# Layer 1 attention: the maxima are added by a selector matmul instead of rows of the query stack, and the mask rows are loaded once per buffer

## The chip, the cores and the metric

The kernel runs on all 8 cores of one Trainium2 chip as one program. Two cores share a sequence: each owns half of its tiles. The time is device microseconds of the slowest core.

## What is computed

Two transformer layers, each a layer norm, an attention and a feed-forward part whose results are added to x. Only the attention of layer 1 (L0 in the reference) is touched. It attends within a token, over the 16 heads:

```python
qkv = (x @ W_qkv + b_qkv).reshape(B, S, 16, 48)
q, k, v = qkv[..., :16], qkv[..., 16:32], qkv[..., 32:]
scores = einsum('bshd,bsgd->bshg', q, k) / 4
attn = softmax(scores, axis=-1)          # over the 16 heads g of the same token
context = einsum('bshg,bsgd->bshd', attn, v)
```

Beside it layer 1 has a soft tree over 256 leaves; layer 2 has causal attention over tokens and a mixture of eight experts with two shared ones. Everything is fp32.

## The kernel before

**Tiles.** Each core works on 1024 tokens as 8 tiles (TB) of 128 tokens (P). For the attention of layer 1 a tile is cut into GT = 16 groups of 8 tokens: 8 tokens times 16 heads fill the 128 rows and 128 columns of one matmul. Four groups share a PSUM bank of 128x512; such an event is a quad, and a tile has Q4 = 4 of them.

**Stacks.** A query or key is split into three bf16 parts whose sum is the fp32 value. The parts are stacked along the partitions, 6 products of 16 rows each (ROWS = 96), so that one matmul sums the products of the parts. Behind these rows come MAXR = 3 rows for the maximum and TG = 8 rows for the mask, which puts NEG between heads of different tokens: ROWS_0 = 107 in all. QS0 and KS0 hold them, with two buffers each; tiles 0, 1, 4, 5, 6, 7 use buffer 0 and tiles 2, 3 buffer 1, two tiles side by side in a buffer. Tile 4 thus takes the place of tile 0, 5 of 1, 6 of 4 and 7 of 5. The columns of a group lie 16 elements apart (`quad_columns`), so these matmuls read with a stride.

**Two passes.** `max0` (L1119) makes the scores of a quad, 4 matmuls, and VectorE takes the maximum over the columns (L798). After four quads `neg0` splits the negated maxima of the tile into three bf16 parts, ns0 (128 x 16 groups x 3). `negT0` (L1128) brings them into rows: for each quad 4 matmuls with the identity write 3x512 to PSUM partitions 96 to 98, and ScalarE (L954) copies them into the three maximum rows of QS0, again with a stride. `exp0` (L1135) makes the scores a second time, transposed, from the full stack: the three rows, against rows of ones in KS0, subtract the maximum. ScalarE takes the exponential (L960), `pv0` (L1144) multiplies with the values, ScalarE copies the result (L965) and stores it by DMA; it is loaded back in another order (`cload0`), normalised (`ctx0`) and projected (`out0`, with a bias matmul of two rows, L1072, ahead of the L1068 products).

**Loading the stacks.** `split0` stores the split queries and keys of two tiles (a chunk) to DRAM (L553). `stack0` loads a tile's stack on SP: three DMAs for keys (L525), three for queries (L528) and, last, mask and maximum rows (`load_rows`, L534), 11 rows broadcast over the 16 heads. A tile of a later chunk reloads the rows of QS0, since the maxima overwrote them; those of KS0 are loaded once per place. `max0` waits for all DMAs of its tile.

**Order.** A list of events (`slot(i)`, `orders()`) sets the order on every engine: each engine walks the whole list and runs what belongs to it. Slot i holds max0 of tile i, neg0, exp0 of tile i-1, ctx0 of i-2, the tree, the projections of the next chunk, the values of i+1, pv0 of i-1, cload0, split0, out0 of i-2, and at its end negT0 of tile i, whose four quads are four events. ScalarE, SP and TensorE are strictly in this order. From slot 6 on the experts of layer 2 are spread between the events (BESIDE); what follows are the keys and values of layer 2 and its attention. `share_banks` gives PSUM banks round robin to events that use one, and TensorE waits for the last reader of the bank.

**Constants.** bias_r lies on partitions 0 and 1 only. GpSimd builds the constants at the start, then the leaf probabilities (`grow_tree`).

## Time and profile before

| | before |
|---|---|
| time, 3 runs | 426.42 us (425.85 to 427.29) |
| span of the profiled execution, slowest core (core 5) | 422.8 us |
| own time of the profiled execution | not recorded beside its span |
| spans of the eight cores | 414.1 to 422.8 us |
| mean granted TensorE clock, die 0 and die 1 | 0.865, 0.863 |
| TensorE matmuls busy | 351.0 us (83%) |
| VectorE, ScalarE, GpSimd busy | 239.7 (57%), 238.8 (56%), 111.4 us (26%) |
| chain that ended last | PE 47%, DMA 16%, ACT 12%, DVE 11% |

The span goes from the first to the last instruction of a core. PE is TensorE, PEld its weight loads, DVE VectorE, ACT ScalarE, POOL GpSimd, SP the queue that issues most DMAs. The granted clock is a share of 2.4 GHz; 0.50 is 1.2 GHz. The ends of matmuls are modelled, and matmuls overlap, so that a group's mean is longer than the distance from one start to the next. In a timeline line stand the start, the time from first start to last end, engine, line, operation and count; in brackets the idle time before it and what ended it.

### The profile page before, as it was taken

How to read it: one execution, taken by the hardware profiler on the slowest of the kernel's cores; microseconds unless marked ns; L12 is line 12 of the kernel's file. 1: busy time of each engine (PE TensorE's matmuls, PEld its weight loads, DVE VectorE, ACT ScalarE, POOL GpSimd, SP SyncE). 2: the span in 40 equal slices, each digit the busy share in tenths (PEclk: the TensorE clock that was granted, in tenths of full speed). 3: DMA queues.
4: the chain of work that ended last, by engine and by line, in shares of the span. 5: the costliest groups of instructions: out<-in, count | busy, mean ns of one | idle time of the engine just before them, and what ended most of it. 6: DMA issues, size and time to landing. Idle time of an engine off the chain costs nothing.

```text
span 422.8 us, 6176 instructions; the slowest of 8 cores (414.1 to 422.8 us)
## 1 busy us (share of the span) xinstructions
PE 351.0 (83%) x2220; PEld 242.1 (57%) x2220; DVE 239.7 (57%) x504; ACT 238.8 (56%) x338; POOL 111.4 (26%) x200
## 2 busy tenths in 40 slices
PE   0844977989799849499979999996989898989894
PEld 0832855866486727466757778774656443444353
DVE  2642622665486326148336877925789597979022
ACT  1520778897878795814595435632313566666751
POOL 2222213030434352414414466321325100000000
PEclk9985856596768665779989999998989999999995
DMA  7653478658675946400503423594200550000001
GB/s 185 127 115 97 59 135 172 98 94 170 127 147 120 197 83 151 78 0 20 157 2 125 125 99 96 156 175 165 99 0 0 93 113 37 2 2 0 2 2 51
DMA packets 77873, 38.85 MB, mean 92 GB/s; under 512 B 54293, under 2 KB 72090, under 8 KB 77458
## 3 DMA queue, kind: packets, MB, share of 16 engines
q1 hardware_dynamic: 75474, 34.22, 37.7%
q10 hardware_dynamic: 2304, 4.20, 3.4%
q8 instruction: 18, 0.29, 0.3%
q14 instruction: 13, 0.11, 0.1%
q0 software_dynamic: 64, 0.03, 0.1%
HBM read 29.27 MB, written 9.22 MB: 91 GB/s over the span
## 4 chain that ended last, share of the span: by engine, by line
PE 47%; DMA 16%; ACT 12%; DVE 11%; issue 6%; SPq 5%; POOL 1%; ACTq 0%; POOLq 0%
PE PS L1068 24%; DMA piece<-scr_rows 7%; PE PS L1119 5%; PE PS L1135 4%; ACT piece L954 4%; PE PS L1220 3%; DMA scr_qk<-piece 3%; ACT piece L1048 3%; PE PS L1257 3%; DVE nmp L868 3%; PE PS L1244 2%; DMA piece<-scr_qk 2%; DMA scr_c<-piece 2%; DMA piece<-in_w_qkv 2%; SPq L528 2%
## 5 line engine op out<-in xcount | busy, mean ns | idle before, releaser
L1068 PE MATMUL PS<-xb,piece 128*128 128x512 f32 (+1 forms) x336 | 90.8, 426 | 6.5 <-ACT piece L954 5.4
L1068 PEld LDWEIGHTS PS<-xb,piece 128*128 128x128 f32 x336 | 67.0, 237 | 18.4 <-ACT piece L954 5.5
L954 ACT CAST piece<-PS 3x512 bf16<-3x512 f32 x32 | 71.1, 2570 | 5.6 <-PE PS L1128 5.1
L868 DVE TENSOR_REDUCE nmp<-PS 128x1 f32<-128x512 f32 (+1 forms) x96 | 53.4, 595 | 25.0 <-PE PS L1223 22.8
L1048 ACT ACTIVATE piece<-PS 128x1024 f32<-128x1024 f32 (+3 forms) x64 | 41.9, 706 | 20.8 <-PE PS L1247 12.8
L1119 PE MATMUL PS<-piece,piece 107*128 107x128 bf16 x128 | 31.7, 414 | 23.9 <-DMA piece<-scr_rows 14.1
L798 DVE TENSOR_REDUCE nm<-PS 128x4 f32<-128x512 f32 x32 | 22.1, 692 | 48.4 <-PE PS L1119 48.4
L1068 PE MATMUL PS<-piece,piece 128*128 128x512 f32 (+1 forms) x216 | 46.2, 356 | 0.0
L1135 PE MATMUL PS<-piece,piece 107*128 107x128 bf16 x128 | 33.6, 415 | 6.8 <-ACT piece L954 6.7
L1119 PEld LDWEIGHTS PS<-piece,piece 107*128 107x128 bf16 x128 | 17.9, 147 | 35.5 <-issue 15.5
L1068 PEld LDWEIGHTS PS<-piece,piece 128*128 128x128 f32 x216 | 34.4, 191 | 6.2 <-issue 0.4
L690 POOL TENSOR_TENSOR piece<-piece,piece 128x512 fp32r<-128x512 f32 x20 | 26.8, 1341 | 37.0 <-ACT piece L1014 37.0
L1220 PE MATMUL PS<-piece,piece 103*128 103x512 bf16 (+1 forms) x96 | 31.8, 353 | 5.3 <-issue 3.2
L686 POOL TENSOR_TENSOR piece<-piece,piece 128x512 f32<-128x512 f32 x16 | 22.4, 1400 | 37.7 <-DVE piece L843 37.7
L1009 ACT ACTIVATE piece<-PS 128x512 f32<-128x512 f32 x20 | 12.0, 598 | 34.7 <-PE PS L1068 34.4
L1244 PE MATMUL PS<-piece,piece 103*128 103x512 bf16 (+3 forms) x128 | 28.7, 300 | 1.7 <-ACT piece L1020 1.0
L1135 PEld LDWEIGHTS PS<-piece,piece 107*128 107x128 bf16 x128 | 17.6, 149 | 20.6 <-ACT piece L954 10.9
L703 DVE TENSOR_TENSOR piece<-piece,piece 128x128 fp32r<-128x128 f32 (+3 forms) x26 | 22.4, 886 | 9.3 <-ACT piece L987 7.1
L1257 PE MATMUL PS<-piece,piece 128*32 128x512 f32 (+3 forms) x256 | 24.8, 444 | 0.3 <-ACT piece L1048 0.3
L627 POOL TENSOR_TENSOR rstd<-var,half 128x1 f32<-128x1 f32 (+1 forms) x10 | 6.5, 650 | 67.5 <-DVE var L713 67.5
L1220 PEld LDWEIGHTS PS<-piece,piece 103*128 103x128 bf16 x96 | 9.2, 98 | 26.0 <-DVE nmp L868 11.1
L923 ACT ACTIVATE piece<-PS,bcols 128x256 f32<-128x256 f32 (+1 forms) x32 | 12.4, 481 | 19.2 <-PE PS L1068 19.2
(141 smaller groups left out, 552.9 us busy)
## 6 DMA issues: line engine op xcount, KB each, us to landing
scr_qk<-piece SPq DMA_DIRECT2D x8, 384.0 KB, 4.1
piece<-scr_qk SPq DMA_DIRECT2D x16, 192.0 KB
piece<-in_w_gate SPq DMA_DIRECT2D x10, 256.0 KB, 4.0
piece<-in_w_up SPq DMA_DIRECT2D x10, 256.0 KB, 3.7
piece<-in_w_down SPq DMA_DIRECT2D x10, 256.0 KB, 4.3
piece<-scr_qk SPq DMA_DIRECT2D x16, 128.0 KB
scr_c<-piece ACTq DMA_DIRECT2D x8, 256.0 KB, 5.2
piece<-scr_c SPq DMA_DIRECT2D x8, 256.0 KB, 3.6
```

Source lines behind the costliest of these rows:

```text
L686: G.tensor_tensor(h, h, cb[r % 2], ALU.mult).then_inc(s["hf_ready"], 1)
L690: G.tensor_tensor(HR[n % NHR][:, 1, :], HS[n % NHS], HR[n % NHR][:, 0, :].bitcast(F32), ALU.subtract).then_inc(s["hlow_ready"], 1)
L703: return V.tensor_tensor(to, whole, high.bitcast(F32), ALU.subtract)
L868: V.tensor_reduce(nmp[:, hh, i, part:part + 1], PS[:, BANK[event], 0:a_width(i, part)], AX.X, ALU.max).then_inc(s["a_maxed"], 1)
L954: A.copy(quad_maxima(*divmod(n, Q4)), in_quads(PS[ROWS:ROWS + MAXR, BANK[event], :])).then_inc(s["nr0_ready"], 1)
L1048: A.activation(PT[n % 2][:, 2 * p:2 * p + 2, 0:w], PS[:, 2 * p:2 * p + 2, 0:w], ACT.Exp, scale=SCALE).then_inc(s["p_ready"], 1)
L1068: last = M.matmul(to, left(a, k), right(z, k), start=start and n == 0, stop=stop and n + 1 == len(passes))
L1119: last = M.matmul(PS[:, BANK[event], c * P:(c + 1) * P], quad_columns(QS0, ROWS_0, n, c), quad_columns(KS0, ROWS_0, n, c), start=True, sto ...
L1135: last = M.matmul(PS[:, BANK[event], c * P:(c + 1) * P], quad_columns(KS0, ROWS_0, n, c), quad_columns(QS0, ROWS_0, n, c), start=True, sto ...
L1220: last = M.matmul(PS[:, BANK[event], 0:w], QS[g][0:ROWS_1, hh, i * P:(i + 1) * P], KS[g][0:ROWS_1, hh, part * C:part * C + w], start=True, ...
L1244: last = M.matmul(PS[:, hh, 0:C - q0], KS[g][0:ROWS_1, hh, n * P:(n + 1) * P], QS[g][0:ROWS_1, hh, q0:C], start=True, stop=not own)
L1257: last = M.matmul(PS[32 * hh:32 * hh + 32, CTX_BANK, q0:C], vaug[:, n, g * G4 + hh, :], PT[n % 2][:, hh, 0:C - q0], start=n == 0, stop=n = ...
```

## The change

The maxima no longer go through the query stack. `negT0` is one event per tile: one matmul transposes the 48 columns of ns0 (16 groups x 3 parts) to PSUM partitions 64 to 111, and ScalarE copies 48x128 to nrT, which has two buffers. `exp0` adds them from there: behind each of its 4 matmuls per quad comes a second one into the same PSUM columns, with `pick` as weights, which has ones in the three rows of the group and zeros elsewhere, over the 48 partitions from 64 on. GpSimd builds pick by a memset and two affine selections; it takes the SBUF columns of bias_r, on other partitions. The stacks have 104 rows in place of 107, `load_rows` loads 8 mask rows in place of 11, and only for the first tile in each place (tiles 0 to 3).

```diff
--- before.py
+++ after.py
@@ -56,7 +56,8 @@
 CH = 2
 NCH = TB // CH
 CT_ = CH * P
-ROWS_0 = ROWS + MAXR + TG
+ROWS_0 = ROWS + TG
+MX0, MX = 64, GT * MAXR
 ROWS_1 = ROWS + MAXR + OWN
 
 
@@ -157,7 +158,7 @@
     of("low1", i - 3)
     of("out0", i - 2)
     of("add0", i - 2)
-    of("negT0", i, True)
+    of("negT0", i)
     of("stats1", i - 2)
     of("tree0", i + 1)
     of("vload0", i + 1)
@@ -305,7 +306,9 @@
         wo_r = sb("wo_r", [P, 2, KD, D], F32R)
         rw_r = sb("rw_r", [P, 2, KD, E], F32R)
         rw_s = sb("rw_s", [P, KD, E])
-        bias_r = sb("bias_r", [2, 4 * D], F32R)
+        pick_at = nc.sbuf_base
+        pick = sb("pick", [P, GT, P], BF16)[MX0:MX0 + MX, :, :]
+        bias_r = nc.alloc_sbuf_tensor_at("bias_r", [2, 4 * D], F32R, offset=pick_at)
         BV0, BOUT, BV, BO = 0, D, 2 * D, 3 * D
         ones_r = sb("ones_r", [2, P], F32R)
         bcols = sb("bcols", [P, 4 * KD])
@@ -361,6 +364,7 @@
         XF0 = [take([CH, KD, P]) for _ in range(2)]
         parts0 = [take([CH, 3, KD, P], BF16) for _ in range(2)]
         V0 = [take([GT, 32]) for _ in range(2)]
+        nrT = [take([P], BF16)[MX0:MX0 + MX, :] for _ in range(2)]
         Vt = [take([H, DK]) for _ in range(2)]
         PT0 = [take([Q4, P]) for _ in range(Q4)]
         CA0 = take([H, P // Q4])
@@ -433,14 +437,14 @@
         flat_rows = scr_rows.rearrange("a b -> (a b)")
         K0 = (MAXR + TG) * P
         K1 = (MAXR + OWN) * T
-        rows_k0 = flat_rows[0:K0].rearrange("(r t) -> r t", t=P)
-        rows_q0 = flat_rows[K0:2 * K0].rearrange("(r t) -> r t", t=P)
+        rows_k0 = flat_rows[MAXR * P:K0].rearrange("(r t) -> r t", t=P)
+        rows_q0 = flat_rows[K0 + MAXR * P:2 * K0].rearrange("(r t) -> r t", t=P)
         rows_k1 = flat_rows[2 * K0:2 * K0 + K1].rearrange("(r t) -> r t", t=T)
         rows_q1 = flat_rows[2 * K0 + K1:2 * K0 + K1 + (MAXR + OWN) * C].rearrange("(r t) -> r t", t=C)
 
         s = {name: ctx.enter_context(nc.semaphore(name)) for name in (
 
-            "folds_loaded bcols_loaded x_loaded others_loaded w0_loaded w_loaded rows_stored const_done fold_done high_done low_done "
+            "folds_loaded bcols_loaded x_loaded others_loaded w0_loaded w_loaded rows_stored const_done pick_ready fold_done high_done low_done "
             "rest_done brow_loaded bsum_ready blow_ready bias_ready consts_ready ones_ready raw0 raw1 ehigh_done elow_done "
 
             "d_step p_step "
@@ -474,7 +478,7 @@
 
 
         LAST_IN_PLACE = {j: max((b for b in range(j) if (buffer0(b), b % CH) == (buffer0(j), j % CH)), default=None) for j in range(TB)}
-        STACK_DMAS = [2 * len(RUNS) + 1 + (LAST_IN_PLACE[j] is None) for j in range(TB)]
+        STACK_DMAS = [2 * len(RUNS) + 2 * (LAST_IN_PLACE[j] is None) for j in range(TB)]
 
         def tokens(j, n=P):
 
@@ -484,11 +488,6 @@
 
             j, b = divmod(u, Q4)
             return stack_[buffer0(j)][0:rows_, j % CH, :, :].rearrange("p h (t g) -> p g (h t)", g=GT)[:, Q4 * c + b, :]
-
-        def quad_maxima(j, b):
-
-            to = QS0[buffer0(j)][ROWS:ROWS + MAXR, j % CH, :, :]
-            return to.rearrange("p h (t c b) -> p b c (h t)", c=Q4, b=Q4)[:, b, :, :]
 
         def key_columns(part, half_):
 
@@ -530,8 +529,8 @@
 
             def load_rows(j):
 
-                for dst, src in ((QS0[buffer0(j)], rows_q0), (KS0[buffer0(j)], rows_k0))[:STACK_DMAS[j] - 2 * len(RUNS)]:
-                    sp.dma_start(dst[ROWS:ROWS_0, j % CH, :, :], src.unsqueeze(1).to_broadcast([MAXR + TG, H, P])).then_inc(stack_0[j], 16)
+                for dst, src in ((QS0[buffer0(j)], rows_q0), (KS0[buffer0(j)], rows_k0)):
+                    sp.dma_start(dst[ROWS:ROWS_0, j % CH, :, :], src.unsqueeze(1).to_broadcast([TG, H, P])).then_inc(stack_0[j], 16)
 
             sp.dma_start(xs[:, 0:OWN, :], xv[:, 0:OWN, :]).then_inc(s["x_loaded"], 16)
             sp.dma_start(w0_s, wv(w_qkv)).then_inc(s["w0_loaded"], 16)
@@ -564,7 +563,7 @@
                     for dst, side in ((KS0[buf], 1), (QS0[buf], 0)):
                         part = lambda p, k: scr_qk0[ch, side, j, p:p + k].rearrange("a d h b t -> a d (h b t)")
                         load_runs(dst[:, j, :, :], side == 1, part, stack_0[n])
-                    if ch > 0:
+                    if ch > 0 and LAST_IN_PLACE[n] is None:
                         load_rows(n)
                 elif kind == "vg0":
                     sp.wait_ge(s["v0_ready"], n + 1)
@@ -643,6 +642,14 @@
             step.did(G.affine_select(out=mask_k[:, :], in_=mask_k[:, :], compare_op=ALU.is_ge, fill=NEG,
                                      base=0, pattern=[[1, P]], channel_multiplier=-1))
             G.tensor_scalar(identb[:, :], ident[:, :], 1.0, None, ALU.mult).then_inc(s["const_done"], 1)
+            pool.wait_ge(s["const_done"], 1)
+            step.did(G.memset(pick, 1.0))
+
+            step.did(G.affine_select(out=pick, in_=pick, compare_op=ALU.is_ge, fill=0.0,
+                                     base=0, pattern=[[-MAXR, GT], [0, P]], channel_multiplier=1))
+            G.affine_select(out=pick, in_=pick, compare_op=ALU.is_ge, fill=0.0,
+                            base=MAXR - 1, pattern=[[MAXR, GT], [0, P]], channel_multiplier=-1).then_inc(s["pick_ready"], 1)
+            pool.wait_ge(s["pick_ready"], 1)
 
             def grow_tree(j):
 
@@ -800,7 +807,7 @@
                 elif kind == "neg0":
                     dve.wait_ge(s["m0_maxed"], Q4 * (n + 1))
                     if n >= 1:
-                        dve.wait_ge(s["n0T_done"], Q4 * n)
+                        dve.wait_ge(s["n0T_done"], n)
                     negated_parts(nm0[:, :], nr0[:, :], [ns0[:, :, p] for p in range(MAXR)]).then_inc(s["n0_ready"], 1)
                 elif kind == "ctx0":
                     c_ = cS
@@ -951,7 +958,9 @@
                     A.activation(gates[:, 0:NODE], gates[:, 0:NODE], ACT.Copy, scale=0.5, bias=0.5).then_inc(s["gate_ready"], 1)
                 elif kind == "negT0":
                     act.wait_ge(s["n0T_done"], n + 1)
-                    A.copy(quad_maxima(*divmod(n, Q4)), in_quads(PS[ROWS:ROWS + MAXR, BANK[event], :])).then_inc(s["nr0_ready"], 1)
+                    if n >= 2:
+                        act.wait_ge(s["e0_scored"], Q4 * (n - 1))
+                    A.copy(nrT[n % 2], PS[MX0:MX0 + MX, BANK[event], 0:P]).then_inc(s["nr0_ready"], 1)
                 elif kind == "exp0":
                     j, b = divmod(n, Q4)
                     if j >= 1:
@@ -1123,17 +1132,20 @@
 
                     if n == 0:
                         pe.wait_ge(s["const_done"], 1)
-                    pe.wait_ge(s["n0_ready"], n // Q4 + 1)
+                    pe.wait_ge(s["n0_ready"], n + 1)
+                    M.matmul(PS[MX0:MX0 + MX, BANK[event], 0:P], ns0[:, :, :].rearrange("p g r -> p (g r)"), identb[:, :],
+                             start=True, stop=True).then_inc(s["n0T_done"], 1)
+                elif kind == "exp0":
+
+                    j, b = divmod(n, Q4)
+                    if b == 0:
+                        pe.wait_ge(s["nr0_ready"], j + 1)
+                    if n == 0:
+                        pe.wait_ge(s["pick_ready"], 1)
                     for c in range(Q4):
-                        last = M.matmul(PS[ROWS:ROWS + MAXR, BANK[event], c * P:(c + 1) * P], ns0[:, Q4 * c + n % Q4, :], identb[:, :],
-                                        start=True, stop=True)
-                    last.then_inc(s["n0T_done"], 1)
-                elif kind == "exp0":
-
-                    pe.wait_ge(s["nr0_ready"], n + 1)
-                    for c in range(Q4):
-                        last = M.matmul(PS[:, BANK[event], c * P:(c + 1) * P], quad_columns(KS0, ROWS_0, n, c),
-                                        quad_columns(QS0, ROWS_0, n, c), start=True, stop=True)
+                        to = PS[:, BANK[event], c * P:(c + 1) * P]
+                        M.matmul(to, quad_columns(KS0, ROWS_0, n, c), quad_columns(QS0, ROWS_0, n, c), start=True, stop=False)
+                        last = M.matmul(to, pick[:, Q4 * c + b, :], nrT[j % 2], start=False, stop=True)
                     last.then_inc(s["e0_scored"], 1)
                 elif kind == "pv0":
```

## Rows read from the trace of the kernel before

**Rows 1.** Windows: us, busy PE, PEld, DVE, ACT, POOL, granted clock, DMA share, GB/s.

```profile
49.19:69.92 20.73, 15.48 (x101) 10.80 (x100) 6.46 (x14) 16.52 (x18) 8.37 (x32) 0.65 0.89 160
69.92:90.80 20.88, 19.03 (x132) 15.07 (x133) 14.18 (x27) 18.48 (x27) 0.49 (x1) 0.69 0.53 94
90.80:111.01 20.21, 16.29 (x114) 12.02 (x115) 9.81 (x23) 16.70 (x20) 6.35 (x27) 0.72 0.82 156
111.01:130.08 19.07, 19.07 (x134) 15.30 (x134) 14.06 (x23) 15.36 (x25) 5.89 (x9) 0.67 0.67 128
130.08:154.00 23.92, 16.34 (x112) 11.57 (x111) 9.26 (x22) 21.61 (x21) 12.70 (x35) 0.72 0.63 138
154.00:184.30 30.30, 24.90 (x146) 18.78 (x147) 10.65 (x19) 18.74 (x20) 8.08 (x19) 0.61 0.47 94
184.30:223.00 38.70, 36.44 (x194) 25.23 (x194) 21.45 (x53) 23.18 (x30) 14.17 (x11) 0.94 0.20 54
115.00:119.00 4.00, 4.00 (x19) 2.72 (x18) 3.86 (x8) 3.95 (x5) 1.27 (x1) 0.50 0.71 110
```

**Rows 2.** Waits, 36 to 262 us: us in total, times, longest us.

```profile
PE PS L1119 <- DMA piece<-scr_rows: 14.1, 4, 6.0
PE PS L1135 <- ACT piece L954: 6.7, 7, 1.4
PE PS L1068 <- ACT piece L954: 5.4, 1, 5.4
```

**Rows 3.** Groups by form: busy us, mean ns; idle before, releasers.

```profile
L954 ACT CAST piece<-PS 3x512 bf16<-3x512 f32 x32 | 71.1, 2570 | 5.6 <-PE PS L1128 5.1 <-ACT piece L965 0.4
L1135 PE MATMUL PS<-piece,piece 107*128 107x128 bf16 x128 | 33.6, 415 | 6.8 <-ACT piece L954 6.7
L980 ACT CAST piece<-PS 128x256 fp32r<-128x256 f32 x8 | 3.1, 382 | 0.9 <-PE PS L1151 0.9
```

**Rows 4.** Timeline, the way to the max0 of tile 6.

```profile
126.17 1.08 PE L1144 MATMUL PS<-piece,piece 128*32 128x128 f32 x32
134.00 2.08 SPq L553 DMA_DIRECT2D scr_qk<-piece  x2
145.14 0.47 SPq L534 DMA_DIRECT2D piece<-scr_rows  x1
154.00 3.92 PE L1119 MATMUL PS<-piece,piece 107*128 107x128 bf16 x16 [6.01 <-DMA piece<-scr_rows]
```

**Rows 5.** Timeline of PE, negT0 of tiles 4 and 7.

```profile
129.10 1.06 PE L1128 MATMUL PS<-identb,ns 128*3 128x128 bf16 x16
207.51 0.39 PE L1128 MATMUL PS<-identb,ns 128*3 128x128 bf16 x4
207.82 1.66 PE L1068 MATMUL PS<-xb,piece 128*128 128x512 f32 x6
```

**Rows 6.** Source line L641: ns min/median/max.

```profile
L641 POOL TENSOR_SCALAR_AFFINE_SELECT mask_q<-mask_q x1: 293/293/293, 17.1 to 17.1; 128x128 bf16<-128x128 bf16 x1
```

**Rows 7.** Timeline of PE, layer 2: first and last of eight.

```profile
392.14 0.23 PE L1244 MATMUL PS<-piece,piece 103*128 103x128 bf16 x1
392.56 0.22 PE L1247 MATMUL PS<-mask_k,identb 128*128 128x128 bf16 x1
```

**Rows 8.** Timeline of PE around a bias matmul.

```profile
406.42 0.62 PE L1068 MATMUL PS<-wo_r,piece 128*128 128x256 f32 x3
406.97 0.38 PE L1072 MATMUL PS<-bias_r,ones_r 2*128 2x256 f32 x1
407.28 0.62 PE L1068 MATMUL PS<-wo_r,piece 128*128 128x256 f32 x3
```

**Rows 9.** Source line L1223, 280 to 310 us: ns min/median/max.

```profile
L1223 PE MATMUL PS<-mask_q,identb x10: 219/221/314, 290.3 to 304.0; 128*128 128x128 bf16 x10
```

**Rows 10.** Timeline of PE, the first expert matmuls.

```profile
179.01 5.49 PE L1068 MATMUL PS<-xb,piece 128*128 128x512 f32 x12 [5.40 <-ACT piece L954]
```

**Rows 11.** Timeline of PE, an expert batch in the last slot.

```profile
218.47 2.43 PE L1068 MATMUL PS<-xb,piece 128*128 128x512 f32 x6
```

## The prediction

> **What bounds the kernel now.** I read the page first, then the busy time of each engine slot by slot, then who waited for whom, then single stretches of TensorE's timeline.
>
> Layer 1's attention runs tile by tile. A slot is the time from one tile's first pass (max0) to the next one's; the first, from 38 us, has no idle time, and from 223 us on nothing that the diff touches runs. [Rows 1] gives the seven between: TensorE is busy for 15.48 of 20.73 us, 19.03 of 20.88, 16.29 of 20.21, 19.07 of 19.07, 16.34 of 23.92, 24.90 of 30.30 and 36.44 of 38.70. So TensorE is the engine to count, and 26 us of idle time are what can be won. [Rows 2] names that time: 14.1 us waiting for the last load of the stacks (scr_rows), 6.7 us (exp0) and 5.4 us (the first expert matmuls) waiting for the copy of L954. [Rows 3] shows that copy: 32 times 2.57 us for 3x512 elements, 71 us of ScalarE.
>
> In the order of TensorE two dependencies set each slot's end: its own program, and the way of the stacks. For tile 6 that way is in [rows 4]: pv0 of tile 3 ends at 127.2, the stores of the split queries and keys go out at 134.0, the stack loads end their issue at 145.6 with scr_rows last, and max0 starts at 154.0 after 6.0 us idle. The stores stand on SP behind the load of tile 3's context, so they follow TensorE's pv0.
>
> **What the change removes.** ScalarE: 32 copies of 2.57 us become 8 copies of 48x128. Their shape is not in the trace. [Rows 3] has 0.38 us for a 128x256 copy and 2.57 for a strided one of 3 rows; half the width of the former, written without strides, is nearest: I take 0.3, and 2.6 is the upper end. About 69 us of ScalarE go, but it is not the engine that bounds: of this only TensorE's waits come back.
>
> TensorE: 128 transposing matmuls (L1128) become 8. [Rows 5] has a tile's 16 in 1.06 us, 0.057 each after the first: 15 fewer give 0.85 us a tile. In the last slot they stand in groups among expert matmuls, and a group of 4 takes from 207.51 to 207.82, so the three groups that go, one of them of 8 matmuls, with the change of array shape at their edges, are some 1.3 us.
>
> DMA: tiles 4 to 7 load no mask rows, tiles 0 to 3 load 8 rows in place of 11. The wait is put down to scr_rows because it is queued last; its issue takes 0.47 us [rows 4], and the loads of queries and keys ahead of it are the larger ones. The gain per slot lies between 0 and the mean wait, 14.1 / 4 = 3.5 us. I take 0.5, the length of its issue, which is the nearest row, and 0.3 where only the rows get fewer.
>
> **What it adds.** GpSimd: a fill and two selections over 48x2048 for the selector. The trace has 128x128 selections of 0.29 us [rows 6]; 16 times that is 4.7 us each and the upper end, so at most 11 us, from 19 to 30. The tree for tile 0 starts at 28.5 and its leaves are wanted at 59: hidden, 0 us. The new wait of ScalarE (negT0 of tile n for exp0 of tile n-2) is for matmuls that ended a slot earlier: 0.
>
> TensorE: 128 selector matmuls, one behind each stacked matmul of exp0. This is the term that decides. Their price from below is [rows 7]: eight matmuls of 128x128 bf16 with their own weights, each with nearly the full row count, start 0.06 us apart. But the selector lies on 48 partitions and starts at 64, so it uses part of the array's rows, while the matmuls around it use nearly all. The only matmuls here with few rows are the biases of L1072 (2 rows), and [rows 8] shows what they do: the last of three L1068 is over at 407.04 and L1072 starts at 406.97; that one is over at 407.35 and the next L1068 starts at 407.28. The follower starts 0.07 us before the end of its predecessor, on both sides; in a series of equal shapes they overlap far more (0.06 us apart at 0.22 long, [rows 7]). The array seems to be emptied at each change of shape.
>
> Applied to exp0: a stacked matmul lasts 0.415 us [rows 3], so the selector starts 0.34 behind it; the selector lasts 0.219 as the other 128x128 ones at full clock [rows 7] and up to 0.314 at half clock [rows 9], so the next stacked one starts 0.15 or 0.24 later. A pair costs 0.49 or 0.59 us, where 16 stacked ones in 3.92 us [rows 4] are 0.23 each: 0.26 added at full clock, 0.35 at half clock. The stretches of stacked matmuls run at 0.50 of the clock, as in the last row of [rows 1]. So 16 x 0.35 = 5.6 us a tile there, 4.8 net of the 0.85.
>
> The Trainium skill has rules on both sides. Its page "TensorEngine Tiling (Array Packing)", section "Key Properties", says that changing the tiling mode, and not merely the tile, drains TensorE; 64 rows by 128 columns is one of the modes it lists. For 2 rows the trace agrees (0.31 us from start to start, 0.07 before the end); for 48 rows no row shows it, and by this rule the sum below holds. "TensorE: Matmul & The Clock Gate", section "Why this matters for your kernels", says that a single matmul of 32 rows takes as long as one of 128; read by itself it would make the sum 418, the first rival's.
>
> **The sum.** Starts of max0, each from the one before by TensorE's busy time in the slot plus 4.8, or from the data where that is later:
> - tile 2: before 69.9; data, 0.3 earlier: 69.6 (TensorE is there at 49.2 - 0.9 + 15.5 + 4.8 = 68.6).
> - tile 3: 69.6 + 19.0 + 4.8 = 93.4 (before 90.8).
> - tile 4: 93.4 + 16.3 + 4.8 = 114.5 (before 111.0).
> - tile 5: 114.5 + 19.1 + 4.8 = 138.4 (before 130.1).
> - tile 6: TensorE 138.4 + 16.3 + 4.8 = 159.5; data: pv0 of tile 3 is later by 3.5 + 5.6 = 9.1, less 0.5: 154.0 + 8.6 = 162.6. The stall stays, 3 us of it.
> - tile 7: 162.6 + 24.9 + 4.8, less 2.2: the first expert matmuls no longer wait until 179.0 [rows 10], and in place of 5.49 us at half clock they need twice the 1.66 of a batch of 6 at full clock. 190.1 (before 184.3): +5.8.
> - last slot: the idle 2.3 us go, the two batches after 218 that lost 1.3 us to a half clock (2.43 us [rows 11] where others take 1.66 [rows 5]) recover, negT0 gives 1.3: -4.9. Its 32 selector matmuls at full clock cost 32 x 0.26 = 8.3: +3.4.
>
> Together +9.2 us. All later stages start from here and TensorE bounds them, so the shift stays. The span of the profiled execution is 422.8 us; its own time stands nowhere, the timed runs have a median of 426.4, and the 3.6 us around the span are taken as unchanged. 426.4 + 9.2 = 435.6.
>
> **Rivals.**
> 1. No emptying: the selectors follow at 0.06 us (0.12 at half clock), as in [rows 7]. A slot then adds 1.9 - 0.85 = 1.0; tiles 3, 4 and 6 wait for data at 90.3, 110.5 and 154.9, tile 7 starts at 154.9 + 24.9 + 1.0 - 2.2 = 178.6 (-5.7), the last slot gives -4.9 + 1.9 = -3.0: 417.7 us, faster. For it speaks that the masks of layer 2 are added in just this way at no visible price; against it, [rows 8]. It decides from a price of about 0.17 us per selector at full clock (0.24 at half): below that the change is faster.
> 2. Part of the emptying is hidden, as the strided reads of the stacked matmuls leave the array time: 0.13 and 0.18 us. The same sum gives -3.2 up to tile 7 and -0.7 after it: 422.5.
> 3. The emptied array looks idle and the clock falls in the last slot too. A batch of six takes 2.75 at half clock (half of the 5.49 in [rows 10]) in place of 1.66; eight batches so: +8.7, 444.3. For it: each slot of stacked matmuls alone falls to 0.50. Against: with expert matmuls between, the mean was 0.94 [rows 1].
> 4. The stack loads were paced by their last DMA and each gains the whole 3.5 us. With rival 1 it makes 414; with my forecast only tile 6's 3 us are open to it: 432.6, inside my range.
>
> **How the numbers follow.** The emptying as priced 0.62 (own range 430 to 441), with the clock lost as well 0.12, part of it 0.10, none 0.16. Time: 435.6. The range goes from 421.5 (takes in rival 2) to 445 (rival 3) and leaves out rival 1. Within 0.3% means 425.1 to 427.7, about what a measurement can tell from no change. Slower: 0.60 + 0.12 + 0.03 = 0.75; the same 0.05; faster 0.20.
>
> **What would show it.** In exp0 a tile's 32 matmuls take about 8 to 9.5 us where 16 took 3.9, with selector and stacked matmul starting 0.34 and 0.15 to 0.25 apart; if they take 5 to 6, rival 1 holds and I am wrong in sign. L954 has 8 instructions of about 0.3 us and nobody waits for it. The wait before tile 3 and tile 4 is gone as TensorE comes later, that before tile 6 is about 3 us. The first expert matmuls run at clock 1.0. The granted clock of the last slot below 0.9 would be rival 3. If the starts of max0 are as forecast up to tile 7 but the end is not, the assumption that the shift stays is wrong.

## The result, and the profile after

The changed kernel takes 443.85 us (median of 4 runs, 441.87 to 445.77), the kernel before 426.77 us beside it (4 runs, 425.85 to 427.29). The ratio is 1.041 with a 95% interval of 1.0362 to 1.0458: 4% slower. All ratios and intervals here leave out executions in which the cores of a die were slower at a lower granted clock; medians and ranges hold every execution. The forecast was 435.6 us in a range of 421.5 to 445.0. The sign came out as forecast, and so did the price of a pair of matmuls; the size did not: the time lies 8 us above the forecast, close to what rival 3 gave (444.3). Two steps of the sum failed, the clock in the last slot and GpSimd's work at the start.

The page of the changed kernel's profiled execution (441.87 us, span 440.1 us, core 0). First the busy time of two engines; then the granted clock in 40 slices; then groups: line, engine, operation, count, busy us, mean ns, idle before.

```profile
PE 384.7 (87%) x2228; PEld 247.6 (56%) x2228; DVE 244.5 (56%) x504; ACT 171.6 (39%) x314; POOL 119.8 (27%) x203
PEclk9955856595859585786896999997899999999996
L1147 PE MATMUL PS<-piece,piece 104*128 104x128 bf16 x128 | 55.4, 433 | 0.0
L1148 PE MATMUL PS<-piece,pick 48*128 48x128 bf16 x128 | 35.1, 274 | 0.0
L1148 PEld LDWEIGHTS PS<-piece,pick 48*128 48x128 bf16 x128 | 12.7, 100 | 29.4 <-issue 29.4
```

L1147 is the stacked matmul of exp0 (L1135 before [rows 3]), L1148 the new selector matmul. In exp0 128 matmuls became 256. The last row shows the price in one place: the weight load of the selector stood idle 29.4 us in 128 pieces, 0.23 us each, for nothing but its turn.

Windows of the changed kernel, columns as in [rows 1]: the seven slots, from the max0 of tile 1 to that of tile 7 and on to the end of the last pv0.

```profile
49.91:71.63 21.72, 19.21 (x101) 11.17 (x101) 7.15 (x16) 6.96 (x16) 6.91 (x29) 0.68 0.81 153
71.63:94.68 23.05, 23.05 (x134) 15.23 (x134) 13.03 (x24) 10.89 (x23) 1.47 (x4) 0.63 0.42 75
94.68:115.86 21.18, 21.18 (x117) 13.06 (x116) 9.79 (x24) 6.27 (x15) 4.65 (x17) 0.68 0.68 147
115.86:139.19 23.33, 23.33 (x136) 15.50 (x136) 12.90 (x26) 10.23 (x22) 8.05 (x18) 0.71 0.55 104
139.19:163.11 23.92, 20.68 (x112) 12.35 (x112) 12.15 (x23) 8.95 (x16) 9.69 (x25) 0.71 0.61 141
163.11:186.81 23.70, 23.43 (x135) 15.09 (x136) 10.48 (x19) 5.92 (x14) 7.82 (x18) 0.64 0.45 102
186.81:241.40 54.59, 54.59 (x260) 34.94 (x260) 24.59 (x58) 16.38 (x32) 18.62 (x23) 0.81 0.18 42
```

Against [rows 1], slot by slot: the busy time of the first five grows by 3.7, 4.0, 4.9, 4.3 and 4.3 us (forecast 4.8 each), the idle time shrinks from 5.3, 1.9, 3.9, 0 and 7.6 to 2.5, 0, 0, 0 and 3.2 us. The sixth has less busy time, not more, since its expert matmuls moved behind it. The last row answers to 184.30:223.00, but reaches to the end of the last pv0: 54.59 us without any idle time, and the clock is 0.81 where it was 0.94.

Waits of TensorE in the changed kernel, 36 to 275 us, and below them the source line of ScalarE's copy.

```profile
PE PS L1128 <- DMA piece<-scr_qk: 12.9, 3, 9.3
PE PS L1128 <- DMA piece<-scr_rows: 2.5, 1, 2.5
PE PS L1077 <- DVE piece L847: 1.1, 1, 1.1
L963 ACT CAST piece<-PS x8: 260/260/261, 51.0 to 220.1; 48x128 bf16<-48x128 f32 x8
```

Of the 26 us in [rows 2] the 12.1 us behind L954 are gone, and 14.1 us on scr_rows became 2.5. The 9.3 us of the first row stand ahead of tile 0; what is left between tiles is 6.1 us, 3.2 of it ahead of tile 6, where the forecast had 3. The copy takes 0.26 us (estimate: 0.3); nothing waits for it.

The pairs in exp0, changed kernel, timeline of TensorE (start, length): first at clock 0.5, then at full clock, then a batch of six expert matmuls late in the last slot. PEld is the load of the selector's weights.

```profile
54.55 0.10 PEld L1148 LDWEIGHTS PS<-piece,pick 48*128 48x128 bf16 x1 [0.22 <-issue]
54.55 0.28 PE L1148 MATMUL PS<-piece,pick 48*128 48x128 bf16 x1
54.76 0.43 PE L1147 MATMUL PS<-piece,piece 104*128 104x128 bf16 x1
55.13 0.29 PE L1148 MATMUL PS<-piece,pick 48*128 48x128 bf16 x1
55.35 0.43 PE L1147 MATMUL PS<-piece,piece 104*128 104x128 bf16 x1
...
195.87 0.43 PE L1147 MATMUL PS<-piece,piece 104*128 104x128 bf16 x1
196.24 0.23 PE L1148 MATMUL PS<-piece,pick 48*128 48x128 bf16 x1
196.39 0.43 PE L1147 MATMUL PS<-piece,piece 104*128 104x128 bf16 x1
...
232.94 2.93 PE L1077 MATMUL PS<-xb,piece 128*128 128x512 f32 x6
```

From stacked to selector 0.37 us in both, back 0.22 at half clock and 0.15 at full clock: a pair costs 0.59 and 0.52 us, forecast 0.59 and 0.49. Each matmul starts 0.06 to 0.08 us before the end of the one ahead of it, as the bias matmul does in [rows 8]. In means over the cores the exp0 of a tile takes 9.3 us (forecast 8 to 9.5). The last row is the loss that the sum did not hold: the batch takes 2.93 us where others take 1.66 [rows 5].

To follow the shift through the layer I worked out the start of every max0 as a mean over the eight cores, from the traces of each kernel. In us, difference to before (starts before: 36.9, 48.4, 68.2, 87.7, 108.9, 127.8, 151.1, 180.8; last pv0 224.1; span 418.8):

| | tile 0 | 1 | 2 | 3 | 4 | 5 | 6 | 7 | last pv0 | span |
|---|---|---|---|---|---|---|---|---|---|---|
| forecast | 0 | | -0.3 | +2.6 | +3.5 | +8.3 | +8.6 | +5.8 | +9.2 | +9.2 |
| the change | +2.2 | +1.1 | +1.9 | +5.6 | +5.8 | +10.3 | +10.8 | +5.0 | +16.5 | +17.0 |
| e4, old order | +2.0 | +1.0 | +1.5 | +5.3 | +5.6 | +10.0 | +10.3 | +7.7 | +18.6 | +17.9 |
| e11, other place of buffers, zero fill | +0.3 | -0.6 | +0.1 | +3.8 | +4.1 | +8.5 | +9.0 | +3.5 | +14.7 | +14.9 |
| e1, selector on 128 rows | +0.6 | -0.7 | -0.1 | -1.0 | -2.5 | -2.8 | -3.3 | -13.3 | -14.7 | -15.1 |

After the last pv0 nothing moves: the shift of +16.5 us there is +17.0 at the end. So the 17 us arise in three places: some 2 before tile 0, some 3 (with the old order 5.7) from there to tile 7, and 11.5 in the last slot, where 3.4 were forecast.

### The profile page after: what moved, and what is told of

Its sections match the earlier page's. It is cut to its first block, busy times and chain, and to the rows that moved or that the text cites. A ratio compares the mean times of both kernels' runs of the same rounds, so it can differ in the third digit from the quotient of the medians.

```text
span 440.1 us, 6127 instructions; the slowest of 8 cores (433.2 to 440.1 us)
## 1 busy us (share of the span) xinstructions
PE 384.7 (87%) x2228; PEld 247.6 (56%) x2228; DVE 244.5 (56%) x504; ACT 171.6 (39%) x314; POOL 119.8 (27%) x203
## 4 chain that ended last, share of the span: by engine, by line
PE 65%; DMA 11%; DVE 11%; ACT 5%; issue 4%; SPq 3%; ACTq 0%
PE PS L1077 29%; PE PS L1147 9%; PE PS L1128 6%; DMA piece<-scr_qk 5%; PE PS L1148 5%; DVE nmp L875 3%; ACT piece L1057 3%; PE PS L1269 3%; PE PS L1232 3%; DMA piece<-scr_rows 2%; PE PS L1256 2%; DMA scr_qk<-piece 2%; DVE piece L710 2%; DMA piece<-in_b_o 2%; PE PS L1081 2%
## 5 line engine op out<-in xcount | busy, mean ns | idle before, releaser
L1077 PE MATMUL PS<-xb,piece 128*128 128x512 f32 (+1 forms) x336 | 89.7, 420 | 2.0 <-DVE piece L847 1.1
L1077 PEld LDWEIGHTS PS<-xb,piece 128*128 128x128 f32 x336 | 65.7, 231 | 13.7 <-DVE piece L847 1.5
L1147 PE MATMUL PS<-piece,piece 104*128 104x128 bf16 x128 | 55.4, 433 | 0.0
L1057 ACT ACTIVATE piece<-PS 128x1024 f32<-128x1024 f32 (+3 forms) x64 | 41.9, 705 | 20.8 <-PE PS L1259 13.0
L969 ACT ACTIVATE piece<-PS 128x512 f32<-128x512 f32 x32 | 19.1, 597 | 70.0 <-PE PS L1148 70.0
L1128 PE MATMUL PS<-piece,piece 104*128 104x128 bf16 x128 | 31.9, 415 | 15.4 <-DMA piece<-scr_qk 12.9
L697 POOL TENSOR_TENSOR piece<-piece,piece 128x512 fp32r<-128x512 f32 x20 | 30.1, 1506 | 49.1 <-ACT piece L1023 49.1
L1148 PE MATMUL PS<-piece,pick 48*128 48x128 bf16 x128 | 35.1, 274 | 0.0
L1128 PEld LDWEIGHTS PS<-piece,piece 104*128 104x128 bf16 x128 | 17.8, 147 | 26.3 <-DMA piece<-scr_qk 9.7
L693 POOL TENSOR_TENSOR piece<-piece,piece 128x512 f32<-128x512 f32 x16 | 21.4, 1338 | 35.7 <-DVE piece L850 35.7
L1148 PEld LDWEIGHTS PS<-piece,pick 48*128 48x128 bf16 x128 | 12.7, 100 | 29.4 <-issue 29.4
L710 DVE TENSOR_TENSOR piece<-PS,piece 128x256 fp32r<-128x256 f32 (+1 forms) x12 | 6.1, 511 | 39.8 <-ACT piece L989 36.4
L1147 PEld LDWEIGHTS PS<-piece,piece 104*128 104x128 bf16 x128 | 18.8, 147 | 14.5 <-issue 1.3
```

The costliest lines, as they stand in the source:

```text
L693: G.tensor_tensor(h, h, cb[r % 2], ALU.mult).then_inc(s["hf_ready"], 1)
L697: G.tensor_tensor(HR[n % NHR][:, 1, :], HS[n % NHS], HR[n % NHR][:, 0, :].bitcast(F32), ALU.subtract).then_inc(s["hlow_ready"], 1)
L710: return V.tensor_tensor(to, whole, high.bitcast(F32), ALU.subtract)
L1057: A.activation(PT[n % 2][:, 2 * p:2 * p + 2, 0:w], PS[:, 2 * p:2 * p + 2, 0:w], ACT.Exp, scale=SCALE).then_inc(s["p_ready"], 1)
L1077: last = M.matmul(to, left(a, k), right(z, k), start=start and n == 0, stop=stop and n + 1 == len(passes))
L1128: last = M.matmul(PS[:, BANK[event], c * P:(c + 1) * P], quad_columns(QS0, ROWS_0, n, c), quad_columns(KS0, ROWS_0, n, c), start=True, sto ...
```

## The experiments

e1 to e4 ran beside one series of the kernel before (median 424.40 us), e5, e8, e9 and e10 beside another (424.22), e11 beside a third (423.28). Ratios go against the series beside which a kernel ran.

### e1: the selector on all 128 partitions

Theory: changing the rows of the array between neighbours empties it. Rival: a second matmul into the same columns costs as much whatever its shape.

```diff
-M.matmul(to, pick[:, Q4 * c + b, :], nrT[j % 2], start=False, stop=True)
+M.matmul(to, pick_all[:, Q4 * c + b, :], nrT_all[j % 2], start=False, stop=True)
...
+for n_ in nrT_all: G.memset(n_, 0.0)
+step.did(G.memset(pick_all[:, :, :], 0.0))
```

The other 80 rows are zero on both sides. For this the selector, the maxima and the bias rows have columns of their own, and some of the expert stage's buffers lie elsewhere (e11 has that part and the zero fill, without the 128 rows).

> The changed kernel with the selector and the transposed maxima on all 128 partitions (rows of zeros outside 64 to 111), so that the second matmul has 128 rows as its neighbours; to make room, cT8 and a staging piece lie elsewhere. Theory A, the array is emptied at each change of shape: nothing is emptied, the selector starts about 0.235 us behind the stacked matmul and the next stacked one 0.06 to 0.15 behind it, a pair is 0.30 to 0.38 us in place of 0.53 and 0.58; time 414 to 422 us. Rival B, it is the second matmul into the same PSUM columns or the strided weight load behind it that costs, whatever the shape: pairs stay above 0.5 us and the time above 440.

Measured: 410.92 us, ratio 0.9678 (0.9635 to 0.9721); theory A had 414 to 422. The timeline of TensorE, then the window of the last slot on core 7, then its waits from 36 to 262 us.

```profile
179.60 0.12 PEld L1155 LDWEIGHTS PS<-piece,pick 128*128 128x128 bf16 x1
179.81 0.24 PE L1155 MATMUL PS<-piece,pick 128*128 128x128 bf16 x1
179.89 0.39 PE L1154 MATMUL PS<-piece,piece 104*128 104x128 bf16 x1
180.10 0.24 PE L1155 MATMUL PS<-piece,pick 128*128 128x128 bf16 x1
...
170.35:213.47 43.12, 43.12 (x263) 30.67 (x262) 23.09 (x56) 16.10 (x33) 16.88 (x23) 0.92 0.23 54
...
PE PS L1135 <- DMA piece<-scr_qk: 20.4, 3, 8.6
PE PS L1135 <- DMA piece<-scr_rows: 6.3, 2, 5.5
```

The same 256 matmuls, and a pair takes 0.29 us instead of 0.52: the selector starts 0.21 behind the stacked matmul, the next one 0.08 behind the selector. The rival falls. The clock of the last slot is 0.92 again. Two more things stand in these rows. The stacked matmuls keep their 104 rows here, beside 128, and nothing is emptied: not every difference in rows costs, 2 and 48 rows did, 104 did not, and where the limit lies was not tried. And the selector's weights are loaded at 179.60, while the stacked matmul ahead of it runs; in the change their load starts at 54.55, together with the selector itself. Whether the array is emptied or the weights can't be loaded ahead, these runs do not separate; "emptied" stands here for both.

### e2: four stacked matmuls, then four selectors

```diff
-    M.matmul(to, quad_columns(KS0, ...), quad_columns(QS0, ...), start=True, stop=False)
-    last = M.matmul(to, pick[...], nrT[j % 2], start=False, stop=True)
+    M.matmul(to[c], quad_columns(KS0, ...), quad_columns(QS0, ...), start=c == 0, stop=False)
+for c in range(Q4):
+    last = M.matmul(to[c], pick[...], nrT[j % 2], start=False, stop=c == Q4 - 1)
```

> The changed kernel with the four stacked matmuls of a quad first and its four selectors (48 rows) behind them. Theory A: two changes of shape per quad in place of eight; a quad takes 3 x 0.234 + 0.37 + 3 x 0.06 + 0.15 = 1.4 us at full clock and about 1.6 at half clock in place of 2.1 and 2.33; time 420 to 427. Rival B (each second matmul into the same columns has its price): the quad stays near 2.1, time above 438.

Measured: 421.38 us, ratio 0.9917 (0.9887 to 0.9947). One quad at half clock, and the last slot of core 6:

```profile
53.37 1.11 PE L1147 MATMUL PS<-piece,piece 104*128 104x128 bf16 x4
54.41 0.60 PE L1149 MATMUL PS<-piece,pick 48*128 48x128 bf16 x4
54.95 1.14 PE L1147 MATMUL PS<-piece,piece 104*128 104x128 bf16 x4
...
175.78:222.16 46.38, 46.38 (x261) 31.56 (x261) 23.64 (x57) 15.99 (x33) 17.18 (x22) 0.89 0.21 50
```

A quad takes 1.58 us instead of the 2.32 of four pairs (4 x 0.58), with the same matmuls in it. Two changes of shape for eight make most of the price go away, and with it the kernel is some 0.8% faster than before, with 1 outside the interval. The price is per change, not per selector.

### e3: no selector at all

```diff
-M.matmul(to, quad_columns(KS0, ...), quad_columns(QS0, ...), start=True, stop=False)
-last = M.matmul(to, pick[...], nrT[j % 2], start=False, stop=True)
+last = M.matmul(to, quad_columns(KS0, ...), quad_columns(QS0, ...), start=True, stop=True)
```

It leaves the maxima of layer 1 unsubtracted, everything else of the change is in it.

> The changed kernel without the 128 selector matmuls: the maxima are not subtracted. It prices everything else of the change. If the sum of the prediction holds with a price of 0 for the selectors: tile 7 starts about 9 us earlier than before, the last slot gives 4.9: 410 to 415. If something other than the selectors costs time (the copy, the later first tile, the order of the events): above 420.

Measured: 409.43 us, ratio 0.9625 (0.9578 to 0.9673), just below the 410 to 415 expected. The mean span of its cores is 403.9 us, that of e1 403.7. That does not make selectors on full rows free: a tile's exp0 takes TensorE 3.7 us in e3 and 5.1 in e1, 0.09 us for each selector (means of the cores). Ahead of the last slot the wait for the stacks' loads hides it: from tile 1 to the last pv0 TensorE is idle for 21.6 us in e3 and 14.8 in e1, and e3 also starts its first max0 1.0 us later. In the last slot, without that wait, e1 takes 41.9 us and e3 40.1. What the rest of the change is worth is about 16 us, more than the 9 of rival 1.

### e4: the change with the old order of the last slot

In the kernel after, one negT0 event a tile replaces four in the written-out order. With three places fewer, expert work slides in among the attention events otherwise.

```diff
-for e in [event] + [None] * (3 if i > TB and event[0] in (...) else 0)]
+for e in [event] + [None] * (3 if event[0] == "negT0" or i > TB and event[0] in (...) else 0)]
-    alone += rest[:cut] + [("logits", 0, 0)]
+    alone += [e for e in rest[:cut] if e is not None] + [("logits", 0, 0)]
```

> The changed kernel with three empty places for the three negT0 events of a tile that went, so that the expert events fall between the same attention events as before. Theory C: in the last slot up to 12 pairs stand in one row now, and the clock falls over them; spread as before it keeps, and 3 to 6 us come back: 438 to 441. Rival D: the emptied array lowers the clock wherever the pairs stand: no change, 442 to 445.

Measured: 443.63 us, ratio 1.0411 (1.0361 to 1.0462), the same as the change, as rival D had it. The order moves some 3 us of the first expert matmuls from ahead of max0 of tile 7 into the last slot (+5.0 against +7.7 in the table) and nothing of the end. So the order is not why the clock fell. The last slot of core 7:

```profile
190.83:245.47 54.64, 54.64 (x262) 34.85 (x261) 24.93 (x60) 17.09 (x33) 16.89 (x14) 0.84 0.23 57
```

### e5: e1, with the mask rows of the queries loaded again for each tile

```diff
-STACK_DMAS = [2 * len(RUNS) + 2 * (LAST_IN_PLACE[j] is None) for j in range(TB)]
+STACK_DMAS = [2 * len(RUNS) + 1 + (LAST_IN_PLACE[j] is None) for j in range(TB)]
...
-                    if ch > 0 and LAST_IN_PLACE[n] is None:
+                    if ch > 0:
```

> The kernel of e1_full_rows, but the mask rows of QS0 are loaded again for tiles 4 to 7, as before the change: that part undone alone. The prediction's price of one such load is 0.5 us where the data sets the start of max0 (tiles 4 and 6 at most): 411 to 413 where e1 had 410.9. Rival 4 (the last load paces the stack, up to 3.5 us each): 417 or more.

Measured: 412.69 us, ratio 0.9723 (0.9692 to 0.9754), e1 has 0.9678: the intervals overlap. In the means of the cores tile 4 starts 0.7 us later than in e1, tile 6 1.3 and tile 7 2.1, the span is 3 us longer. Waits of TensorE:

```profile
PE PS L1135 <- DMA piece<-scr_rows: 19.5, 5, 7.0
PE PS L1135 <- DMA piece<-scr_qk: 8.4, 1, 8.4
```

19.5 + 8.4 = 27.9 us in all, against 6.3 + 20.4 = 26.7 in e1. The wait moved from one name to the other with hardly a change in its length: whichever load is queued last is the one named. Rival 4, 3.5 us a slot, falls; the term taken for it (0.5 us, its issue) is near the 0.7 of tile 4.

### e8: e1, with the biases on 128 rows too

```diff
-bias_r = sb("bias_r", [2, 4 * D], F32R)
-ones_r = sb("ones_r", [2, P], F32R)
+bias_r = sb("bias_r", [P, 4 * D], F32R)
+ones_r = sb("ones_r", [P, P], F32R)
+G.memset(bias_r[:, :].bitcast(F32), 0.0)
```

> The kernel of e1_full_rows, and the 28 bias matmuls of two rows get 128 rows too (ones, against zeros below the two bias rows). Theory A: each lost about 0.19 us on either side at full clock, 0.29 at half clock; 28 x 0.38 = 10.6 us, less what lies beside waits for data: 401 to 406, with the bias matmul followed at 0.12 to 0.2 us in place of 0.31. Rival B (few rows as such cost nothing, it is the first matmul of a group or the weights in fp32r): 410 to 412.

Measured: 410.20 us, ratio 0.9656 (0.9628 to 0.9683); not to be told from e1 (0.9678), though its mean span is 1.3 us shorter. Theory A (401 to 406) is missed, and the time lies where rival B had it. The distances closed all the same: from a bias matmul to its follower 0.31 us in e1 and 0.13 in e8 (medians over all cores). So the price went, as in e10 below, and what it was worth did not show in the time. Half of the 28 stand behind the last pv0, and there TensorE was at half clock for 25.2 us in e8's profiled execution and 8.1 in e1's; e11, without this edit, has 21.1 there. That the clock took the gain back fits this and is not shown.

### e9: 48 rows, on partitions 0 to 47

```diff
-MX0, MX = 64, GT * MAXR
+MX0, MX = 0, GT * MAXR
```

with the buffers where e1 has them.

> The kernel of e1_full_rows with the selector again on 48 rows, but on partitions 0 to 47 in place of 64 to 111. Theory A (the number of rows makes the shape): pairs of 0.53 and 0.58 us again, time 438 to 446. Rival E (it is the start at partition 64): pairs below 0.38 us, time below 416.

Measured: 439.15 us, ratio 1.0347 (1.0293 to 1.0401). The timeline of TensorE:

```profile
51.62 0.41 PE L1154 MATMUL PS<-piece,piece 104*128 104x128 bf16 x1
51.97 0.23 PE L1155 MATMUL PS<-piece,pick 48*128 48x128 bf16 x1
52.13 0.43 PE L1154 MATMUL PS<-piece,piece 104*128 104x128 bf16 x1
52.49 0.28 PE L1155 MATMUL PS<-piece,pick 48*128 48x128 bf16 x1
52.71 0.14 PEld L1154 LDWEIGHTS PS<-piece,piece 104*128 104x128 bf16 x1
```

The gaps are those of the change (0.36 and 0.22), and the time is in the range of theory A. Where the 48 rows begin doesn't matter, how many there are does.

### e10: the kernel before, with only its biases on 128 rows

The diff is that of e8, in the kernel before.

> The kernel before, with only the 28 bias matmuls on 128 rows: the same price at another place, without anything of the change. Theory A: 5 to 10 us less than before (ratio 0.976 to 0.988), as some of the 28 lie in slots that wait for ScalarE or for data. Rival B: ratio 0.997 to 1.003.

Measured: 419.43 us (416.45 to 423.39), ratio 0.9855 (0.9809 to 0.9902). The timeline of TensorE:

```profile
399.73 0.40 PE L1070 MATMUL PS<-wo_r,piece 128*128 128x256 f32 x2
399.96 0.28 PE L1074 MATMUL PS<-bias_r,ones_r 128*128 128x256 f32 x1
400.08 0.51 PE L1070 MATMUL PS<-wo_r,piece 128*128 128x256 f32 x3
400.43 0.28 PE L1074 MATMUL PS<-bias_r,ones_r 128*128 128x256 f32 x1
400.55 0.28 PE L1070 MATMUL PS<-wo_r,piece 128*128 128x256 f32 x1
```

The product behind a bias starts 0.12 us after it; with 2 rows it was 0.31 (406.97 to 407.28 in [rows 8]). 28 matmuls at 0.19 us are 5.3 us; the median is 4.8 us lower, and the ratio is in the range of theory A, with 1 outside its interval. So the kernel before paid for emptying too, and the row on which the forecast leaned shows the same mechanism. Why e8 gains less over e1 by the same edit is open.

### e11: e1 with the selector on 48 rows again

```diff
-M.matmul(to, pick_all[:, Q4 * c + b, :], nrT_all[j % 2], start=False, stop=True)
+M.matmul(to, pick[:, Q4 * c + b, :], nrT[j % 2], start=False, stop=True)
```

This is the whole difference to e1; the place of the buffers and the zero fills stay.

> The one difference to the kernel with full rows (410.9 us, ratio 0.968) is that the selector and negated maxima are read on the 48 partitions from 64 again; the difference to the kernel after is where the buffers lie (selector and bias rows in columns of their own, first expert weights elsewhere) and the zero fill. If the rows alone make the gain and the buffers nothing, this kernel takes what the one after takes, 1.041 of before, with its first max0 2 us late as there. If the buffers are worth the 2 us before the first slot and a part of the last slot, as the kernel with rows 0 to 47 suggests (439.15, 1.035), it takes 439, ratio 1.03 to 1.035, with the first max0 at 36 to 37.5 us in the mean of the cores. If the buffers made the gain of the kernel with full rows, it takes 411.

Measured: 439.44 us (438.45 to 440.09), ratio 1.0372 (1.0319 to 1.0424). The last slot of core 1:

```profile
186.63:242.85 56.22, 56.22 (x261) 36.08 (x261) 24.59 (x58) 16.38 (x32) 17.33 (x17) 0.77 0.18 41
```

One line makes the difference between 0.968 and 1.037: 7% of the time, 28 to 30 us, or 0.22 to 0.23 us for each of the 128 selectors. The expectation with buffers that matter (439 us, first max0 at 36 to 37.5) is met in the time and in the start (37.2 us); its ratio, 1.03 to 1.035, is narrowly missed. Place of the buffers and zero fill together are worth the 2 us ahead of tile 0 (+0.3 against +2.2 in the table); which of the two, see below. Against the change the ratios 1.037 and 1.041 have intervals that overlap.

## Why the prediction came out as it did

**The bound.** Right in that TensorE was the engine to count: the change left it hardly any idle time and still lost, since its own program grew. But the 26 us of idle time were not the measure of what could be won. e1 and e3 win 14 to 16 us and are still idle for 14.8 and 21.6 us from tile 1 to the last pv0, where the kernel before is for 24.7 (means of the cores); in e3 most of the gain is a shorter program and less time at half clock.

**What was removed.** The waits behind L954 are gone, as forecast. But the removed part is worth more than the sum had: rival 1's way of counting gave 417.7, and e1, which is that rival made real, took 410.9. In shifts against before, that sum has +0.9 at tile 6, -5.7 at tile 7 and -8.7 at the last pv0; e1 has -3.3, -13.3 and -14.7. So 4.2 us of the gap arise ahead of tile 6, where the sum let the data set the start, and 3.4 in the slot from tile 6 to tile 7; the last slot gives 1.6 back. In the slot of tile 6 some 2.7 us are expert matmuls that only moved behind it, as e4 shows for the change (+7.7 against +5.0 in the table). There I had also counted 2.2 us for the end of a half clock [rows 10]; the time at half clock in this slot fell from 22.8 us to 13.8. What shortened the way of the data ahead of tile 6 was not taken apart.

**The price of a selector.** Right: 0.59 and 0.52 us a pair, forecast 0.59 and 0.49. The inference from 2 rows [rows 8] to 48 held. By the rule of the Trainium skill, "TensorEngine Tiling (Array Packing)", section "Key Properties", a change of tiling mode drains the engine; the trace agrees for 48 rows (0.36 and 0.22 us at half clock, wherever they begin), and e11 against e1 turns nothing but this. By the Trainium skill, "TensorE: Matmul & The Clock Gate", section "Why this matters for your kernels", a single matmul of 32 rows takes as long as one of 128. For the matmul's own length the trace agrees (0.23 us of 48 rows, 0.24 of 128); for what it costs among neighbours of another row count the runs say otherwise, 0.22 us more for each.

**The slots up to tile 7.** Right within a microsecond: take the 2 us before tile 0 off the row "the change", and the shifts -0.3, +2.6, +3.5, +8.3, +8.6 stand against -0.3, +3.4, +3.6, +8.1, +8.6. Tile 7 came at +2.8 in place of +5.8 since some 3 us of expert matmuls moved behind it; with the old order (e4) it is +5.7. I had taken the order of the events as given and not seen that fewer negT0 events move the place where the expert matmuls begin.

**The last slot: the larger step that failed.** The sum had -2.3 (idle) - 1.3 (half clock recovered) - 1.3 (negT0) + 8.3 (selectors) = +3.4. Measured was +11.4, and in e4, which has the order on which the sum was built, +10.8. Split by what TensorE did, start to start, as means over the cores, before and e4: exp0 7.3 and 17.3 (+10.0, forecast +8.3); negT0 2.6 and 0.2 (-2.4, forecast -1.3); the expert products, with the idle time between them, 26.7 and 29.8 (+3.1, forecast -2.3 - 1.3 = -3.6). The first two miss by 0.6 together, the third by 6.7. It is the clock: within the expert products TensorE was at half clock for 3.9 us before and 12.2 in e4. From the start of max0 of tile 7 to the last pv0, TensorE was at half clock for 5.5 us before, 21.7 us in the change, 20.3 in e11, 18.6 in e4, 12.4 in e2, 5.4 in e1 and 5.3 in e3 (the granted clock of all: 0.937, 0.802, 0.815, 0.829, 0.870, 0.935, 0.934). With the pairs the clock fell; with the selectors on full rows (e1, one line from e11), or with none, it did not; with a fourth of the changes of shape it fell less; the order made little of it. I had counted every selector there at full clock and added a recovery of 1.3 us that did not come.

**Rivals.** Rival 3 is in part what happened. Its mechanism is shown, and its sum (444.3) is nearest to the measured time; but it reaches that with eight batches at half clock (+8.7 over my sum), where the products missed by 6.7 and the rest is the 2 us at the start, which it did not hold, less small terms; that it comes within 1 us is in part luck. I gave it 0.12, because the mean clock had been 0.94 in [rows 1]. That row is of a slot in which next to nothing was emptied (one bias matmul), so it was no evidence on the case at hand, while the windows of stacked matmuls at 0.50, which stood beside it, were. Rivals 1 and 2 fell with the pairs, rival 4 with e5.

**Before tile 0: a term put at nothing that was not.** The first max0 comes 2.2 us later. I had put GpSimd's new work at 0 us, since the tree does not wait for it. It is VectorE that pays. Changed kernel, core 0:

```profile
21.44 2.07 POOL L648 TENSOR_SCALAR_AFFINE_SELECT pick<-pick 48x2048 bf16<-48x2048 bf16 x1
21.68 2.37 DVE L780 TENSOR_TENSOR piece<-piece,piece 128x512 bf16<-128x512 f32 x1
```

L780 ends the split of the first chunk's queries, and again that of its keys; the stores and the loads of tile 0's stack follow. Without a selection beside it, it takes 0.69 us, as on all cores of the kernel before; beside one it takes 2.37. One of the two runs beside a selection on every core of the change, e2, e3 and e4, where the first max0 comes at 38.3 to 39.0 us in the mean. In e1, e5, e8, e9 and e11 (36.8 to 37.5 us) the zero fills stand ahead of the selections and push them behind both on 33 of 40 cores; there the first max0 comes at 36.7 us, on the other 7, where one still overlaps and takes 2.37 us, at 39.0. So the 2 us go with the time at which the selections run. No run moved the selections alone, and whether the place of the buffers has a part of its own is not shown, since no kernel has the one without the other. The new instructions themselves are shorter than I had them: a fill and two selections, changed kernel, from its lines by source.

```profile
L646 POOL MEMSET pick<- 48x2048 bf16 x1 | 1.8, 1799 | 0.1
L648 POOL TENSOR_SCALAR_AFFINE_SELECT pick<-pick 48x2048 bf16<-48x2048 bf16 x1 | 2.1, 2069 | 0.1
L650 POOL TENSOR_SCALAR_AFFINE_SELECT pick<-pick 48x2048 bf16<-48x2048 bf16 x1 | 2.3, 2341 | 0.1
```

6.2 us, where the upper end was 11.

**The shift stays.** Right: +16.5 us at the last pv0, +17.0 at the end.

## What to carry to other kernels

Before adding small matmuls between large ones, compare their row counts with their neighbours': here 48 rows between 104 cost some 0.22 us at each of 128 places and turned a 3% gain into a 4% loss, and zero rows up to 128 (one line, no more instructions on TensorE) gave the gain back; where that can't be done, group the small ones, as e2 does. When a step puts gaps into TensorE, don't cost its neighbours at the clock that a row without such gaps shows: the clock fell with the gaps here, so price them at both levels. Work on an idle engine is not free because nobody waits for it: look at what runs beside it, as the selections beside L780. And a wait put down to the transfer queued last says little of what that transfer costs: e5 moved 13 us from one name to another at a price of 2 to 3 us.

## What the hardware did that I had not expected

- With the emptied array the neighbours lose clock: with pairs at 0.52 to 0.59 us among the expert matmuls the half-clock time of the last slot rose from 5.5 to 21.7 us, and a batch of six took 2.93 us in place of 1.66. e1 has as many matmuls and 5.4 us.
- 48 rows from partition 0 and 48 from partition 64 act alike (0.36 and 0.22 us from start to start in both).
- The kernel before carried the same cost in its 28 bias matmuls of 2 rows: 128 rows of them, 126 zero, and it takes 419.43 instead of 424.22 us (ratio 0.9855, 0.9809 to 0.9902).
- 104 rows beside 128 cost nothing visible (0.08 us from selector to stacked matmul in e1), 48 beside 104 do.
- A selection of 48x2048 on GpSimd stretched the VectorE subtraction beside it: 2.37 us in place of 0.69, on each of the 39 cores (of 72 in nine kernels) where the two overlap and on no other. There the first max0 came some 2 us later.

The fastest kernels seen are e8 (410.20 us) and e1 (410.92 us): the change with its selector on full rows, some 3% faster than the kernel before and 7% faster than the change as it was made.
